# Six first-product tiles of the second graph layer moved into the attention stage, with three smaller reorderings

**Trace summary.** The page is one execution under the profiler, slowest core; times in us unless marked ns, Lnnn a source line. Parts: engine busy times, 40 slices in busy tenths (PEclk is TensorE's granted clock), DMA queues, the critical chain, the costliest instruction groups (busy, mean ns, idle before and its releaser), DMA issues. The chain is left out here.

```text
span 1577.1 us, 25304 instructions
## 1 busy us (share of the span) xinstructions
PE 1432.4 (91%) x9784; PEld 1352.9 (86%) x9784; DVE 741.5 (47%) x1511; ACT 582.7 (37%) x1293; POOL 315.0 (20%) x374
## 2 busy tenths in 40 slices
PE   5799899999999699999999999397999999889975
PEld 4688899999999699999998998297999999767763
DVE  7667333131322356765765766412222222267766
ACT  2358512121322255755755655411111111214434
POOL 0001000000000257457458446200000000000012
PEclk9999999999999799999999999798999999999998
DMA  9231342222322603212212203692211113642402
GB/s 226 36 91 30 121 143 87 87 86 82 118 67 79 172 1 83 57 33 78 57 34 77 59 19 132 228 194 79 64 52 56 59 59 85 184 131 79 116 28 92
DMA packets 141371, 140.32 MB, mean 89 GB/s; under 512 B 41274, under 2 KB 128210, under 8 KB 140890
## 3 DMA queue, kind: packets, MB, share of 16 engines
q1 hardware_dynamic: 138087, 128.15, 28.7%
q0 software_dynamic: 3184, 10.84, 2.4%
HBM read 94.77 MB, written 44.19 MB: 88 GB/s over the span
## 5 line engine op out<-in xcount | busy, mean ns | idle before, releaser
L1213 ACT ACTIVATE att_feat<-att_ps_z,att_neg_max 125x256 f32<-125x256 f32 x320 | 133.6, 479 | 150.0 <-DVE att_neg_max L1317 68.8
L1317 DVE TENSOR_REDUCE att_neg_max<-att_ps_z 125x2 f32<-125x512 f32 x160 | 103.3, 683 | 55.5 <-PE att_ps_z L1425 54.6
L132 PE MATMUL sage_ps_p<-late_wn_hi,turned_hi 128*125 128x256 f32 x320 | 91.2, 285 | 21.3 <-DVE late_wn_lo L1675 21.3
L1166 POOL TENSOR_TENSOR att_k_lo<-att_feat,att_k_hi 125x512 fp32r<-125x512 f32 x80 | 107.3, 1341 | 6.4
L132 PE MATMUL sage_ps_s<-late_ws_hi,turned_hi 128*125 128x256 f32 x320 | 91.2, 285 | 10.1 <-DVE sage_mid L1700 10.1
L1738 PE MATMUL sage_ps_a<-sage_p_hi,late_adj 125*125 125x256 f32 x400 | 96.4, 281 | 0.0
L1740 PE MATMUL sage_ps_a<-sage_p_lo,late_adj 125*125 125x256 f32 x400 | 96.3, 281 | 0.0
L132 PE MATMUL sage_ps_p<-graph_wide_hi,turned_hi 128*125 128x256 f32 x320 | 90.8, 284 | 4.7 <-PEq L92 2.8
L133 PE MATMUL sage_ps_p<-late_wn_lo,turned_hi 128*125 128x256 f32 x320 | 91.2, 285 | 0.0
L133 PE MATMUL sage_ps_s<-late_ws_lo,turned_hi 128*125 128x256 f32 x320 | 90.8, 284 | 0.0
L134 PE MATMUL sage_ps_p<-late_wn_hi,turned_lo 128*125 128x256 f32 x320 | 90.8, 284 | 0.0
(11 more groups left out here) (283 smaller groups left out, 4499.3 us busy)
## 6 DMA issues: line engine op xcount, KB each, us to landing
sage_raw_f<-in_L_ffn_w SPq DMA_DIRECT2D x16, 512.0 KB, 4.3
adj_dram<-graph_adj SPq DMA_DIRECT2D x1, 5468.8 KB
late_adj<-adj_dram SPq DMA_DIRECT2D x5, 1093.8 KB
att_raw_v<-v SPq DMA_DIRECT2D x8, 625.0 KB
oT_hi<-att_att_hi SPq DMA_DIRECT2D x40, 125.0 KB, 1.7
oT_lo<-att_att_lo SPq DMA_DIRECT2D x40, 125.0 KB, 2.0
turned_hi<-hT_hi SPq DMA_DIRECT2D x8, 625.0 KB
turned_lo<-hT_lo SPq DMA_DIRECT2D x8, 625.0 KB
```

What stands on the lines that cost most here:

```text
L132: pe.matmul(out, lh, rh, start=first, stop=False)
L1166: nc.gpsimd.tensor_tensor(k_lo[0:M, t % 2, :], feat[0:M, t % 2, :], k_hi[0:M, t % 2, :].bitcast(F32), ALU.subtract).then_inc(k_ready, 1)
L1213: last = nc.scalar.activation(feat[0:M, t % 2, h * NF:(h + 1) * NF], ps_z[t % 2][0:M, h * NF:(h + 1) * NF], ACT.Exp, bias=neg_max[0:M, t % ...
L1317: nc.vector.tensor_reduce(neg_max[0:M, t % 2, :], ps_z[t % 2][0:M, :].rearrange("p (h f) -> p h f", h=2), AX_X, ALU.max, negate=True).then ...
```

**Starting point.**

| what | value |
| --- | --- |
| median of 3 runs | 1580.56 us (1580.38 to 1581.25) |
| profiled execution | 1578.88 us, span 1577.1 us |
| TensorE matmul (PE) busy | 1432.4 us, 91% |
| VectorE (DVE) busy | 741.5 us, 47% |
| ScalarE (ACT) busy | 582.7 us, 37% |
| GpSimd (POOL) busy | 315.0 us, 20% |

**Reference program.**

```python
# x: 1250 x 1024 nodes, 20000 edges (src, dst), dst sorted
def layernorm(x): return (x - mean(x)) / sqrt(var(x) + 1e-5)
def sage(h, W_self, W_neigh, b):
    mean = segment_sum(h[src], dst, 1250) / maximum(degree, 1)
    return h @ W_self + mean @ W_neigh + b
def feature(x, proj):                       # 16 heads of 64, 256 features
    z = einsum('bhtd,hdf->bhtf', x, proj)
    return exp(z - max(z, axis=-1))

xn = layernorm(x)
h = relu(sage(xn, W_self0, W_neigh0, b0))
gnn = sage(h, W_self1, W_neigh1, b1)
q, k, v = split(xn @ w_qkv, 3)              # to heads
qf, kf = feature(q, proj), feature(k, proj)
kv, z = kf^T v, 1 / (qf . sum(kf) + 1e-6)
mix = (qf kv z) @ w_out + b_out
x = x + gnn + mix
out = x + ffn(layernorm(x))                 # quantized activations and weights, conv, silu
```

**Change tried.**

1. Attention stage: while its last stores run, TensorE makes the first six (`FILL`) of the ten products `p` of the second layer's first panel, in the banks of the query and key products. GpSimd and DVE split that panel's weights during the last pair; ACT and DVE keep the products. `h` is loaded in three blocks of columns, each when the last query product has read that block, with a semaphore each.
2. Attention stage: of the key features, the top part of odd tiles is made by ACT and that of even tiles still by GpSimd. GpSimd subtracts for both.
3. Second layer: it begins with product 6; of the five adjacency pieces three are asked for at the beginning and two later; the split of the next panel's neighbour weights moves from ahead of the aggregation to its middle, that of the self weights from behind the sixth product to behind the eighth. Output weights have other places in memory.
4. Nodes stage: tiles 0 and 1 are loaded apart; the statistics of a tile are made ahead of the rest of the one before; three of the four first weight splits go from DVE to GpSimd; transposes stand in the middle of the product before; four banks instead of two hold windows of the adjacency.

```diff
@@ stage_nodes
-    LOADS = ((0, 2), (2, 3), (3, 4), (4, 6), (6, 8), (8, NT))
+    LOADS = ((0, 1), (1, 2), (2, 3), (3, 4), (4, 6), (6, 8), (8, NT))
     FIRST = 4
+    AHEAD = RING - 1
...
+        ps_ring = ps_w + [b[:, 0:WC].rearrange("p (a d) -> p a d", d=W) for b in bank[0:2]]
...                                                          # GpSimd
+            for i in range(1, FIRST):
+                k = first_weights(i)
+                pool.wait_ge(wv_hi_ready, i + 1)
+                nc.gpsimd.tensor_tensor(wide_lo[:, k, :], wide_raw[:, k, :], wide_hi[:, k, :].bitcast(F32),
+                                        ALU.subtract).then_inc(wv_rest_ready, 1)
...                                                          # VectorE
             count()
+            moments(0)
+            layernorm(0)
             first_edges()
-            layernorm(0)
-            split_first(0)
+            split_first()
             turned_rest(0)
-            for i in range(1, FIRST):
-                split_first(i)
+            moments(1)
+            layernorm(1)
+            moments(2)
             turned_rest(1)
-            layernorm(1)
+            layernorm(2)
+            moments(3)
...
             def keep_window(w):
                 act.wait_ge(window_done, w + 1)
-                nc.scalar.copy(adj[0:M, :, w * W:(w + 1) * W], ps_w[w % 2][0:M, :, :]).then_inc(window_kept, 1)
+                nc.scalar.copy(adj[0:M, :, w * W:(w + 1) * W], ps_ring[w % 4][0:M, :, :]).then_inc(window_kept, 1)
...                                                          # TensorE
+                    if k == KC // 2 and u + 1 < NT:
+                        turn(u + 1)
                     pe.matmul(out, xT_hi[:, k, tile(t)], hi[:, k, :], start=(k == 0), stop=False)
...
@@ stage_attention
+FILL = 6
...                                                          # SyncE
                 if hp == HP - 1:
-                    sp.wait_ge(g_done["q"], HP * CT)
-                    for part, dram in ((xT_hi, hT_hi_dram), (xT_lo, hT_lo_dram)):
-                        for k in range(KC):
-                            sp.dma_start(part[:, k, :].bitcast(F32), dram[k * P:(k + 1) * P, :]).then_inc(h_in, 16)
+                    for c in range(CT):
+                        sp.wait_ge(g_done["q"], hp * CT + (c + 1))
+                        for part, dram in ((xT_hi, hT_hi_dram), (xT_lo, hT_lo_dram)):
+                            sp.dma_start(part[:, :, cols(c)].bitcast(F32), panel(dram[:, cols(c)], 0, WIDTH[c])).then_inc(h_in[c], 16)
...                                                          # GpSimd
             def split_k(hp, t):
-                pool.wait_ge(feat_ready, hp * (2 * NT) + (t + 3))
-                pool.wait_ge(kv_added, hp * NT + (t + 1))
-                nc.gpsimd.tensor_copy(k_hi[0:M, t % 2, :], feat[0:M, t % 2, :]).then_inc(k_hi_ready, 1)
-                pool.wait_ge(k_hi_ready, hp * NT + (t + 1))
+                if t % 2 == 0:
+                    pool.wait_ge(feat_ready, hp * (2 * NT) + (t + 3))
+                    pool.wait_ge(kv_added, hp * NT + (t + 1))
+                    nc.gpsimd.tensor_copy(k_hi[0:M, 0, :], feat[0:M, 0, :]).then_inc(k_even_ready, 1)
+                    pool.wait_ge(k_even_ready, hp * STEPS + (t // 2 + 1))
+                else:
+                    pool.wait_ge(k_odd_ready, hp * STEPS + (t // 2 + 1))
                 nc.gpsimd.tensor_tensor(k_lo[0:M, t % 2, :], feat[0:M, t % 2, :], k_hi[0:M, t % 2, :].bitcast(F32),
                                         ALU.subtract).then_inc(k_ready, 1)
...
+                if hp == HP - 1:
+                    pool.wait_ge(next_in, 16)
+                    for n in "qk":
+                        pool.wait_ge(w_ready[n], HP)
+                    nc.gpsimd.tensor_copy(wn_hi[:, :, :], next_raw[:, :, :]).then_inc(wn_hi_ready, 1)
...                                                          # ScalarE
+            def odd_top(hp, t):
+                act.wait_ge(feat_ready, hp * (2 * NT) + (t + 3))
+                act.wait_ge(kv_added, hp * NT + (t + 1))
+                nc.scalar.copy(k_hi[0:M, 1, :], feat[0:M, 1, :]).then_inc(k_odd_ready, 1)
...
                     features(hp, 2 * s + 1, 2 * s + 1)
+                    if s == STEPS - 1:
+                        odd_top(hp, 2 * s + 1)
                     if s in KEEP:
                         keep("q", hp, KEEP[s])
+                    if s < STEPS - 1:
+                        odd_top(hp, 2 * s + 1)
...
+            def keep_p(t):
+                act.wait_ge(p_done, t + 1)
+                nc.scalar.copy(p_parts[t][0], ps_g[t % 2][0:M, 0:PW]).then_inc(p_hi_ready, 1)
...
             keep_out(HP - 1, 3)
+            keep_p(0)
             keep_out(HP - 1, 4)
+            for t in range(1, FILL):
+                keep_p(t)
...                                                          # VectorE, last pair
+                    elif s == 2:
+                        dve.wait_ge(wn_hi_ready, 1)
+                        for n in "qk":
+                            dve.wait_ge(g_done[n], HP * CT)
+                        nc.vector.tensor_tensor(wn_lo[:, :, :], next_raw[:, :, :], wn_hi[:, :, :].bitcast(F32),
+                                                ALU.subtract).then_inc(wn_ready, 1)
...                                                          # TensorE
             multiply(HP - 1, 4)
+            pe.wait_ge(wn_ready, 1)
+            pe.wait_ge(t_ready["q"], HP * 2 * CT)
+            for t in range(FILL):
+                pe.wait_ge(h_in[((t + 1) * M - 1) // CW], 32)
+                if t >= 2:
+                    pe.wait_ge(p_ready, t - 1)
+                exact_product(pe, ps_g[t % 2][0:M, 0:PW],
+                              [(xT_hi[:, k, tile(t)], xT_lo[:, k, tile(t)], wn_hi[:, k, :], wn_lo[:, k, :])
+                               for k in range(KC)]).then_inc(p_done, 1)
@@ stage_sage1
+        S_AFTER = NT - 3
...                                                          # SyncE
-            for i in range(PAIRS):
-                at = slice(2 * i * M, 2 * (i + 1) * M)
-                spread_dma(sp, adj[:, i, :, :].bitcast(F32), adj_dram[:, :, at], adj_in[i])
+            for i in range(3):
+                load_adj(i)
...
                 for t in range(NT):
+                    if first and t in (1, 3):
+                        load_adj(3 + t // 2)
+                    if first and t == 4:
+                        load_next(j)
...                                                          # ScalarE; VectorE likewise
-            def step(j, last=False):
+            def step(j, first=0, last=False):
+                for t in range(first, NT):
+                    act.wait_ge(p_done, j * NT + (t + 1))
+                    nc.scalar.copy(p_hi[t], ps_p[t % 2][0:M, 0:PW]).then_inc(p_hi_ready, 1)
+                    if t == S_AFTER:
+                        split_w("s", j)
                 for t in range(NT):
-                    act.wait_ge(p_done, j * NT + (t + 1))
-                    nc.scalar.copy(p_hi[0:M, t, :], ps_p[t % 2][0:M, 0:PW]).then_inc(p_hi_ready, 1)
-                    if t == NT // 2:
-                        split_w("s", j)
-                if not last:
-                    split_w("n", j + 1)
-                for t in range(NT):
+                    if not last and t == NT // 2:
+                        split_w("n", j + 1)
                     act.wait_ge(agg_done, j * NT + (t + 1))
...                                                          # TensorE
+            pe.sem_inc(p_done, FILL)
+            step(0, first=FILL)
+            with pe.Fori(1, NPAN) as j:
+                step(j)
```

More of the change, by code:

```diff
@@ L272, in _ @@
                 sp.dma_start(wide_raw[:, k, :], panel(w_v, 0, HALF)[:, k, :]).then_inc(wv_first_in[i], 16)
-            for i in range(1, len(LOADS)):
+                if i == 0:
+                    load_x(1)
+            for i in range(2, len(LOADS)):
                 load_x(i)
@@ L332, in layernorm @@
                 link(last)
-                nc.vector.tensor_scalar(r(0), mv[0:M, a:b, 1], EPS_LN, None, ALU.add).then_inc(var_ready, 1)
+                nc.vector.tensor_scalar(rs[0:M, 0, a:b], mv[0:M, a:b, 1], EPS_LN, None, ALU.add).then_inc(var_ready, 1)
+            def layernorm(i):
+                a, b = LOADS[i]
+                r = lambda n: rs[0:M, n, a:b]
                 dve.wait_ge(root_ready, i + 1)
                 link(nc.vector.reciprocal(r(2), r(1)))
[L337 to L340, removed]
+                for t in range(a, b):
+                    one_of = lambda n: rs[0:M, n, t:t + 1]
+                    nc.vector.tensor_scalar(one_of(3), one_of(2), one_of(2), one_of(0), ALU.mult, ALU.mult).then_inc(chain[0], 1)
+                at[0] += b - a
+                dve.wait_ge(chain[0], at[0])
+                link(nc.vector.tensor_scalar(r(4), r(3), -0.5, 1.5, ALU.mult, ALU.add))
+                for t in range(a, b):
+                    one_of = lambda n: rs[0:M, n, t:t + 1]
```

(162 more changed lines are left out.)

104 lines of the change are left out of this document (57 added, 47 removed).

**Forecast.** TensorE, busy 91% of the span, sets the time, so its standstills count. Credits 17 + 2.5 + 6 + 2.5 + 7 + 9 = 44 us give 1537 us, range 1525 to 1553, with chance 0.94 of faster.

**Effect.** Faster: a run takes 1.6% less time than it did.

The changed kernel takes 1554.37 us (median of 4 runs, 1551.47 to 1558.79); the kernel before, beside it, 1580.47 us. The ratio is 0.9844 (95% interval 0.9812 to 0.9876), so 26 us are gained where 44 were forecast. The profiled execution after took 1553.17 us, its span 1551.3 us, 25.8 us less than the 1577.1 us of before.

A forecast was written before the change was run, and what follows sets the result against it.

The forecast's parts named there:

- The border: Between attention and second layer: six of ten first products, 2.8 us each, go into TensorE's 21.3 us gap; 17 us credited.
- a TensorE that stays warm: Around the gap between attention and second layer: some 5 us of TensorE work no longer at half clock; 2.5 us.
- The key features: In attention: odd key features on ScalarE shorten GpSimd's chain, for which TensorE waits 12.0 us in 16 places; 7 us.
- The delay of the exponentials by ScalarE's extra copies: Attention, strongest opposite case: 40 copies delay exponentials over 1 us each, late adjacency eats the rest; about 1588 us; slower 0.03.
- The first stage: Nodes stage: waits for normalised nodes (15.9 us) and one-hot columns (4.4 us) shrink, GpSimd's weight splits slow first product; 9 us.
- The panel's sum: Second layer's aggregation: TensorE's 10.1 us wait for DVE's sum shrinks as the weight split moves to mid-aggregation; 6 us credited.
- the clock's 2.5 us: Second layer's aggregation stretch, where the clock was 0.83: 2.5 us credited for the clock, besides the shorter wait.

**Why the forecast of 1537 us was too low.**

The kernel became 26 us faster (0.9844 of the time before). The main cause is the border between attention and the second layer: from the last attention product to the first aggregation TensorE needs 38.1 us instead of 55.2, which is 17.1 of the 25.8 us between the two profiled executions. The attention itself gave 7.5 us. Of the 18 us that are missing against the forecast of 44, 8.5 are missing in the first stage, 4 in the second layer behind the border and 2.4 at the border; 3.6 are a longer tail. The runs below were measured beside the kernel before at 1577.41 us or close to it; there the changed kernel's ratio gives 1552.8 us, with which their times compare.

**The border: size nearly right, reason only in part, so partly luck.** The forecast was 17 us for six products moved into a standstill of 21.3 us, and 2.5 us for a TensorE that stays warm. Measured were 17.1 us in all. 2.5 us went to a new wait for the first adjacency piece, which is needed 25 us earlier. With one product moved instead of six, the border took 42.9 us, 4.8 more than with six, and the kernel only 4 us more (1557.14 us). By the forecast's price of 2.8 us a product, five would have been worth 14. Most of the gain thus came from the rest of the edit: the forecast took the standstill as given, but it became shorter by itself. With the one product, the next stage's first matmul came 12.8 us after the last attention product instead of 21.3. Two things in it are seen: the neighbour weights, whose split took from 1018.89 to 1023.25 at the head of the second layer, are ready, and the final stores no longer stand behind a 10 MB load; with that load asked for late again (and one product moved), the 12.8 us became 15.6 and the whole border 3.0 us longer. The remainder of the 17.1 us, about 9 us without the five products (4.8) and the earlier load (3.0), holds the first product, 2.8 us, and the weight split, 4.4; these two were only read from traces and not tried alone, and some 2 us are not assigned.

**The key features: right.** The forecast was 7 us, for ScalarE making the top part of odd tiles in GpSimd's place. The attention gave 7.5 us, TensorE's wait for GpSimd fell from 12.0 to 4.6 us, and with the odd tiles' top part on GpSimd again the wait was 11.6 us, the attention 10.8 us longer and the kernel took 1560.38 us, 7.6 us more (the intervals of the two ratios just overlap). That 10.8 is more than 7.5 means that the other edits cost the attention some 3 us in these profiles, which the forecast did not have; by what is open. The delay of the exponentials by ScalarE's extra copies, which the forecast feared, did not come: TensorE's wait for the features rose from 3.4 to 4.7 us, and stayed at 4.7 without these copies.

**The first stage: here the forecast failed.** The step was to credit 9 us because the waits for normalised nodes and one-hot columns shrink. They did shrink, by more than that (15.9 to 2.9 us, 4.4 to nothing), and by 100 us TensorE had done 10 us more work. Yet the first layer started only 0.5 us earlier. ScalarE now reached the split of the last value weights before their load had come, waited 16.2 us, and TensorE stood 15.7 us and restarted at a granted clock of 0.50, the lower of its levels (1.2 GHz). The load was late because SyncE asked for it behind 50 edge-list loads, whose loop takes about 90 us in both kernels (89.7 before, 91.8 after). With only this load moved to GpSimd's queue, the kernel took 1539.48 us, 13 us less, and the first layer started 18 us earlier. The same edit in the kernel before changed nothing (ratio 1.0002): there the load had not been waited for, and it could be asked for only about 4 us before the loop's end, against 21 us in the changed kernel, whose earlier products free its place sooner. I had read which waits get shorter, and not which load the faster engines would meet next, though the profile of before had it: asked for at 102.8 us, used at 109.9.

The Trainium skill, in "DMA: Bandwidth & Descriptors" (Issuing engines are not separate DMA queues), says that issuing from several engines only saves the time of the sequencer that issues, usually small beside the transfer. The first half agrees with this case, where that saving was worth 13 us; the second does not, since 50 loads of 4 KB held SyncE for 91.8 us, mostly 1.6 us each, where one landed a median of 1.8 us after its issue.

**The panel's sum: 4.5 us instead of 8.5.** The forecast took 6 us off a wait of 10.1 and 2.5 us for the clock. The 6 us came: the wait went down to 4.0. It is the clock's 2.5 us that did not: for as many matmuls (2457 recorded, 2459 before) TensorE was busy 1.6 us longer (294.7 us instead of 293.0), as the clock was 0.87 in the first 12.8 us, behind the new wait for the adjacency, and the pause of 4.0 us still brought it to 0.50 for a while. The 4.0 us are left since ScalarE still stands, for 8.4 us, at the split of the next weights, whose load landed behind an adjacency piece, and makes the aggregate's mean only behind it. Asking for them earlier gained nothing (1553.97 us): the wait became 7.0 us, for rows of `x` that were now last in the queue. Here the other order of loads only chose who waits.

**The tail: 3.6 us longer, not counted in the forecast, and no run ties it to the change.** The tail lasted 211.6 us before and 215.2 after, and 211.6 to 219.2 in the profiles of the six other kernels tried; the 219.2 belong to the kernel before with only the two weight loads moved. Near its start TensorE waits for the last output weights, 3.5 us before, 5.7 after and 4.2 to 6.0 in the others, each from one profile.

Had the first stage given 9 us and the sum its 8.5, 12.5 us more, the kernel would have taken about 1542 us, inside the range of 1525 to 1553 that was forecast.

**What to carry to other kernels.**

When a change makes a stage's engines faster, list the loads of that stage with the time at which each is asked for and the time at which its first user comes to it. What is left of that time after the load itself is the margin: the user can come earlier by that much before it waits, however many other waits disappear. Here 7.1 us lay between the two, and if the load took the 5.3 us that it took in the changed kernel, the margin was under 2 us (an estimate). Ask also what holds the issue: here a loop of 50 small loads on one engine, which ended at nearly the same time in either order (102 and 106 us). A load that stands behind such a loop can be given to another issuing engine; ahead of the loop this one would have needed a place of its own. And a gap that one edit fills may also be closed by its other parts, so undo them one at a time before crediting the filling.

**What the runs showed of the hardware that was not expected.**

- The issue of one 4 KB edge-list load by SyncE is recorded as 0.39 us, but in its loop they came 1.6 us apart (the 14 distances between the last 15 add up to 21.9 us), and the first one took 15.1 us while the bulk loads of nodes and weights were under way (DMA share above 1.0).
- After a standstill of 15.7 us TensorE's granted clock was 0.50 in the 5 us in which it worked again (115 to 120 us), 0.92 in the next 5 and 1.00 after that.
- A store of 125 KB that SyncE asked for behind a 10 MB load kept GpSimd waiting 5.4 us where the load began 27.9 us ahead of the last attention product (the kernel before), 6.1 us where it began 31.9 us ahead (one product moved, the load asked for late), and 1.0 us where it began 34.9 us ahead (the changed kernel, and the one with one product moved).
